# Turns of expert_down moved behind the gate and up products of the ternary FFN

**Trace summary.** The page is one execution under the profiler, slowest core; times in us unless marked ns, Lnnn a source line. Parts: engine busy times, 40 slices in busy tenths (PEclk is TensorE's granted clock), DMA queues, the critical chain, the costliest instruction groups (busy, mean ns, idle before and its releaser), DMA issues.

```text
span 79.1 us, 1992 instructions; the slowest of 8 cores (77.8 to 79.1 us)
## 1 busy us (share of the span) xinstructions
PE 68.8 (87%) x551; PEld 55.8 (71%) x551; DVE 59.4 (75%) x278; ACT 46.6 (59%) x85; POOL 32.0 (40%) x45
## 2 busy tenths in 40 slices
PE   1999899997698988989595788999999999999970
PEld 1988679785597976568464463566677979999960
DVE  1463368888848887672989979997899899979640
ACT  0705447699388515635659998895999989000000
POOL 4515600060000003200088999999949924700000
DMA  0778998992000000000000000000000000001001
GB/s 0 208 189 152 248 184 235 340 288 74 16 4 0 8 0 0 0 0 4 0 0 8 0 0 4 4 0 0 0 0 8 0 0 0 0 0 37 0 0 33
DMA packets 5408, 4.05 MB, mean 51 GB/s; under 512 B 277, under 2 KB 5014, under 8 KB 5398
## 3 DMA queue, kind: packets, MB, share of 16 engines
q1 hardware_dynamic: 5110, 3.80, 18.8%
q10 hardware_dynamic: 288, 0.13, 0.6%
HBM read 3.80 MB, written 0.13 MB: 50 GB/s over the span
## 4 chain that ended last, share of the span: by engine, by line
PE 46%; DMA 16%; DVE 8%; issue 8%; SPq 7%; ACT 5%; POOL 4%; DVEq 0%; ACTq 0%; POOLq 0%
DMA down_in<-in_L_ffn_expert_down 16%; PE summed L701 9%; PE work L701 9%; PE ring L685 5%; PE ring L688 4%; PE ring L715 2%; PE summed L715 2%; PE work L730 2%; DVE top L1319 2%; DVE hh L1235 2%; PE ring L641 1%; SPq L295 1%; SPq L285 1%; POOL cand L362 1%; PE work L688 1%
## 5 line engine op out<-in xcount | busy, mean ns | idle before, releaser
L378 POOL TENSOR_TENSOR weight<-sim 128x1024 f32<-128x1024 f32 x6 | 11.3, 1912 | 0.0
L799 ACT ACTIVATE weight<-ring 128x1024 f32<-128x1024 f32 x8 | 8.0, 1018 | 1.4 <-PE ring L688 1.2
L1383 DVE SCALAR_TENSOR_TENSOR weight<-ring,theta,weight 128x1024 f32<-128x1024 f32 x6 | 7.6, 1280 | 1.0 <-ACT weight L799 0.9
L701 PEld LDWEIGHTS summed<-ident,weight 128*128 128x128 f32 x64 | 7.3, 141 | 1.4 <-issue 0.5
L394 POOL TENSOR_TENSOR weight<-weight,mask 128x1024 f32<-128x1024 f32 x3 | 7.2, 2406 | 2.6 <-ACT mask L1005 2.6
L701 PE MATMUL summed<-ident,weight 128*128 128x128 f32 x64 | 8.0, 273 | 0.1
L701 PE MATMUL work<-ident,weight 128*128 128x128 f32 x64 | 7.3, 272 | 0.0
L701 PEld LDWEIGHTS work<-ident,weight 128*128 128x128 f32 x64 | 7.1, 141 | 0.0
L421 PE MATMUL summed<-warm_in 128*128 128x128 bf16 x51 | 5.5, 284 | 1.6 <-DVE warm_in L1052 1.6
L329 POOL TENSOR_TENSOR rstd<-var_eps,mhalf 128x1 f32<-128x1 f32 x2 | 1.2, 602 | 14.0 <-DVE var_eps L1100 14.0
L1383 DVE SCALAR_TENSOR_TENSOR weight<-weight,theta 128x512 f32<-128x512 f32 (+1 forms) x7 | 6.5, 971 | 0.0
(11 more groups left out here) (235 smaller groups left out, 176.1 us busy)
## 6 DMA issues: line engine op xcount, KB each, us to landing
wq_in<-in_L_ffn_wq SPq DMA_DIRECT2D x2, 512.0 KB, 9.8
down_in<-in_L_ffn_expert_down SPq DMA_DIRECT2D x1, 512.0 KB, 12.7
up<-in_L_ffn_expert_up SPq DMA_DIRECT2D x1, 512.0 KB, 13.0
ffn_in<-in_L_ffn_w_gate SPq DMA_DIRECT2D x1, 256.0 KB, 5.2
ffn_in<-in_L_ffn_w_up SPq DMA_DIRECT2D x1, 256.0 KB, 6.9
ffn_in<-in_L_ffn_w_down SPq DMA_DIRECT2D x1, 256.0 KB, 6.7
keys_in<-in_L_ffn_keys SPq DMA_DIRECT2D x1, 256.0 KB, 7.0
xin<-in_x SPq DMA_DIRECT2D x1, 128.0 KB, 3.2
```

Of the source, the lines that this page charges most:

```text
L378: tt(weight[:, u, :].rearrange("p (i j) -> p i j", j=NK), half[:, 0, :].unsqueeze(2).broadcast_to([P, NK, NK]), half[:, 1, :].unsqueeze(1) ...
L701: last = mm(sums[t][:, c, :], weight[:, u, c * P:(c + 1) * P], ident[:], start=(at == 0 and c % 4 == 0), stop=(at == HEADS - 1 and c % 4 = ...
L799: cp = lambda o, i: nc.scalar.activation(o, i, ACT.Copy)
L1383: stt(w[:, cols], source[:, cols], theta[:, t, h:h + 1], w[:, cols], ALU.is_ge, ALU.mult).then_inc(selected, 1)
```

**Starting point.**

| what | value |
|---|---|
| median time of 3 runs | 80.35 us (80.13 to 80.5) |
| the profiled execution's own time | 80.82 us |
| its span, on the slowest core (core 4) | 79.1 us |
| spans of the eight cores | 77.8 to 79.1 us |
| granted TensorE clock, every core | 1.000 |
| busy share of PE, DVE, ACT, POOL | 87%, 75%, 59%, 40% |
| share of the load of `expert_down` in the page's chain of waits | 16% |
| `expert_down`, issue to landing, core 4 | 12.7 us |
| the same, cores 0, 1, 2, 3 | 11.7, 11.5, 10.6, 11.7 us |
| the same, cores 5, 6, 7 | 10.8, 10.4, 12.1 us |
| idle of PE ended by that landing, core 4 and core 0 | 1.1 and 0.4 us |
| the same, cores 2, 5 and 6 | none listed |

**Task.**

```python
# layer 0's feed-forward: weights rounded to -1, 0, 1, activations to 8 bits
gate = silu(bitlinear(x, w_gate))
up = bitlinear(x, w_up)
x = x + tanh(g_ffn[0]) * bitlinear(gate * up, w_down)
# then layer 1's attention, and its feed-forward of 1024 experts
wd = expert_down[final_idx]
hidden = einsum('btd,bthkd->bthk', x_norm, wd)
hidden = gelu(hidden, approximate=False) * relu(final_scores)
out = einsum('bthk,bthkd->btd', hidden, wu)      # wu = expert_up[final_idx]
```

**Change tried.** In TensorE's order both calls of `turn_down` move behind `fold_keys(2)`, in place of 18 keep-warm products, and 12 keep-warm products instead of 5 stand ahead of the gate and up products. In ScalarE's order both copies of the turned blocks move from either side of the SiLUs to behind the copy of the first turned tile of `hh`.

```diff
             pe.wait_ge(wqT_ready, 1)
-            turn_down(0)
             pe.wait_ge(keysT_ready, 1)
-            keep_warm(5, bank[1][:, 0:P])
+            keep_warm(12, bank[1][:, 0:P])
             pe.wait_ge(hqT_ready, 1)
             pe.wait_ge(w_mean_ready, 2)
             gate_and_up(0)
             pe.wait_ge(wqT_ready, 2)
             gate_and_up(1)
-
-            turn_down(1)
             fold_keys(0)
             fold_keys(1)
             turn_ternary(bank[1], 2)
             fold_keys(2)
-            keep_warm(18, spare_fold)
+            turn_down(0)
+            turn_down(1)
             turn_hidden(0)
...
-            turned_down(0)
             act.wait_ge(adeq_ready, 2)
             for t in range(T):
                 silu_of(t)
-            turned_down(1)
             ternary(2, bank[1])
             load_table(ACT.Exp)
             act.wait_ge(hh_turned, 1)
             nc.scalar.activation(flat(hhT[:, 0]), ring[0][:, 0:512], ACT.Identity,
                                  bias=minus_round[:, 0:1]).then_inc(hhT_ready, 1)
+            turned_down(0)
+            turned_down(1)
             turned_xs(0, 0)
```

**After the run.** New time over old: 0.9897, so faster.

| | before | changed |
|---|---|---|
| median time | 80.53 us (80.13 to 81.84, 6 runs) | 79.67 us (79.61 to 79.80, 6 runs) |
| longest span in the profiled execution | 79.1 us | 78.1 us |
| time of the profiled execution | 80.82 us | 79.61 us |

The ratio is 0.9897, with a 95% interval of 0.986 to 0.9934: 0.86 us faster by the medians, outside the half per cent. The ratios leave out executions that are some per cent longer, mostly with cores at a lower granted clock (here the one of 81.84 us; without it the difference is 0.83 us), readings by core use cores of 0.997 and above, and where at most one execution was left no ratio is given.

The account below looks back on a forecast made before the run. The slowest core was taken to wait for a load: core 4 would fall from 79.1 to 78.0 us, leaving 78.3 as longest span, 0.8 us less; 0.55 us was taken off for a typical execution, giving 79.8 us, range 79.1 to 80.3.

Parts of the forecast that it names:

- landing wait: Ahead of the gate and up products on core 4: TensorE stands 1.06 us until the load of `expert_down` has landed.
- Core 4's gate products start 1.1 us earlier, when `hqT` is there: TensorE, gate and up products: start near 20.0 instead of 21.12 us, once `hqT` and 12 warm products are through.
- The turns fit in behind the fold, the copies into idle time of ScalarE: Before the turn of `hh`: two turns of about 0.5 us each replace 18 warm products of 1.17 us; ScalarE idles there.
- VectorE can take the whole shift: VectorE at the SiLU: its idle of 1.34 us leaves room for the whole shift; SiLU taken from about 21.45.
- A core without the wait saves 0.2 us, as a half turn and 5 warm products exceed 12: Core 5, before the gate products: saves only that excess, about 0.2 us, so 78.3 us becomes the longest span.
- The profiled execution loses 0.8 us of its longest span, a typical one 0.55 us in all: Whole execution: longest span 79.1 to 78.3 us; a typical execution, 0.47 us below the profiled one, has less wait to lose.
- The forecast moved spans and took the rest of the time as fixed: Whole execution: the saving was counted from core spans alone, 0.55 us typically, with no change forecast outside them.

**Why the prediction was right in its sum and wrong in its make-up.**

The kernel went from 80.53 to 79.67 us, ratio 0.9897 (0.986 to 0.9934). The forecast was 79.8 us, by a saved wait for the load of `expert_down`. That it came so near is in part luck, as most of the gain has another cause: **ScalarE's and TensorE's programs were shifted and shortened, and that took away delays that hang on the place of an instruction in its program.** They are 0.3 us at the SiLU, 0.14 us in a gap of TensorE 22 us later, and at least a part of 0.3 us between the end of the work and the end of the execution.

The measure by core is the time from TensorE's turn of the rounded tokens (the input of the gate and up products) to the core's end: 59.42 to 60.20 us before, 58.96 to 59.12 after. With the kernel before left in its old order, the landing wait removed by turning other data, one empty wait added to ScalarE and 11 warm products taken from TensorE, it was 58.96 to 59.11 us, that of the changed kernel, and the ratio was 0.9916 (0.9868 to 0.9964). With the landing wait alone removed the ratio was 0.9977 (0.9915 to 1.0039).

- *Core 4's gate products start 1.1 us earlier, when `hqT` is there.* Right mechanism, size 0.91 us: they start 1.31 us after the turn of the rounded tokens, 2.22 before. The forecast took `hqT`'s end for the start; 0.36 us lie between the two, before and after, on cores that do not wait for the load.
- *The turns fit in behind the fold, the copies into idle time of ScalarE.* Right: TensorE still idled 0.57 us ahead of the turn of `hh`, and on core 5 it was 21.13 us before and 21.14 us after from the start of `hh` to the turn of the normalised tokens, where the gap of TensorE lies.
- *VectorE can take the whole shift.* Right on core 4, and just: its queue comes free for `hh` at 21.26 us, within 0.1 us of the end of the SiLU, and this now sets the start.
- *A core without the wait saves 0.2 us, as a half turn and 5 warm products exceed 12.* This step failed twice. The products saved 0.00 us there (1.30 us after the turn in both kernels), since they waited for `hqT`: in the changed kernel with the first half turn put back alone it was still 1.28 to 1.30 us on the cores with an early load. And such a core saved 0.44 us all the same, in two places that the forecast did not have. One is the SiLU, which started 0.37 us after its wait had ended. One empty instruction ahead of it took this down to 0.05 us with the copies in place (59.43 us from turn to end became 59.13), and two empty ones brought 0.36 us back in the changed kernel (58.99 became 59.3). The other is the gap on TensorE, which 11 warm products more brought back on all eight cores of the changed kernel and 11 fewer took away on all eight of the old order.
- *The profiled execution loses 0.8 us of its longest span, a typical one 0.55 us in all.* The side was right, the reason was not the one that counted. The profiled one lost 79.1 - 78.1 = 1.0 us of span and 1.2 us of time, the medians 0.86. The landing wait alone gave 0.17 us of mean core span. In the profiled execution, whose slowest core was the one with the latest load, it gave at most 79.1 - 78.55 = 0.55 us, as core 5, at 78.55 us, had no wait.
- *The forecast moved spans and took the rest of the time as fixed.* It was not: time less longest span was 1.84 us in the mean for TensorE's old program (87 executions of four kernels, 1.57 to 2.22) and 1.54 us for the new (20 executions of two, 1.50 to 1.59). With 11 warm products more the changed kernel had 1.78 us, what the kernel before had on that chip (1.77): nothing of the 0.3 us was left. With 11 fewer the old order had 1.68 us: 0.08 us less than the kernel before on the same chip, 0.16 less than over all chips. So the number of products in TensorE's program is part of the cause, and the order matters too; what ties this time to them stays open.

By terms: 0.30 + 0.14 us on the cores and 0.30 us outside the spans are 0.74 us of the 0.86 in the first comparison, of which the last term is only in part shown to come from the program's length; the landing wait adds 0.1 to 0.2 us in a typical execution by the spans, too little for its time to be told from none, and up to half a microsecond where the latest core has the latest load. That these delays are the fetching of instructions fits the packets named "instruction", one of which moved from behind the end to ahead of it, but it was argued, not shown: nothing was run that changes the fetching alone.

**What to carry to other kernels.**

Read every core, not only the slowest. Here the cores that never waited for the load got faster too, and that alone said that the wait was not the whole story. Where a profile has "issue" between a fulfilled wait and an instruction on an idle engine, and the same work elsewhere starts without it (here 0.37 us against 0.05), put one empty instruction ahead: if the delay goes or moves to another instruction, it belongs to the place and not to the work. Filler counts too: 11 products that cost nothing where they stood made a difference of 0.14 us 20 us later and of up to 0.24 us behind the end, so a change in the number of instructions must be held against a version of equal length before its gain is put down to the new order.

**What the runs showed of the hardware that was not expected.**

- Where ScalarE's 60th traced instruction was a SiLU, the first or the second, it started 0.35 to 0.38 us after its wait, in all eight runs (of seven kernels) with a SiLU there, with a copy ahead of it or none. As the 58th or 61st instruction the first SiLU started 0.05 us after its wait.
- With TensorE's old program a 16 KB packet of queue 8 comes 0.9 to 1.7 us after the end of a core, and the time outside the span scatters from 1.57 to 2.22 us. With the packet some 2.5 us ahead of the end it is 1.50 to 1.59 us, with none near the end on nearly all cores 1.65 to 1.72 us. The packet's place alone does not set it: in the changed kernel with the first half turn put back (7 products fewer) the packet comes 0.9 to 1.0 us after the end, and the time outside is a steady 1.58 to 1.66 us.
- The gap of 0.14 us on TensorE appears with the old length of its program on cores whose gate products came in time or up to 0.3 us late by the load, and not on cores where they came 0.4 to 1.1 us late. Why the moment matters was not tried.
